# Two-layer graph network on one core: first layer with pair-wide vector work, five of eight pieces transposed by PE

## The edit

Marking, product and masking take two pieces (2048 columns) at a time; the mark grows to four banks of PSUM, and one transpose buffer in PSUM remains instead of two. PE transposes pieces 0, 2, 4, 6 and 7, the DMA engines 1, 3 and 5, with buffers of their own for the transposed parts (three and two places) instead of a common ring of four. Most stages stand one piece further ahead. A semaphore for each y buffer, raised by its store, is waited for where the buffer is next filled, instead of at the end of each block. ACT issues its copy for a DMA piece ahead of that for a PE piece. The loads, the exponential and the tail of a block stay as they are.

```diff
-    LOAD_AHEAD, SUM_AHEAD, SCALE_AHEAD, MASK_AHEAD = 20, 17, 16, 15
-    EXP_AHEAD, HIGH_AHEAD, LOW_AHEAD, DMA_AHEAD, PE_AHEAD, PSUM_LOW_AHEAD = 6, 5, 4, 3, 3, 2
-    HIGHS = 3
+    LOAD_AHEAD, SUM_AHEAD, SCALE_AHEAD, MASK_AHEAD = 21, 18, 17, 15
+    EXP_AHEAD, HIGH_AHEAD, LOW_AHEAD, DMA_AHEAD, PE_AHEAD, PSUM_LOW_AHEAD = 6, 6, 5, 4, 3, 3
+    BY_PE, BY_DMA = [0, 2, 4, 6, 7], [1, 3, 5]
+    PE_PLACES, DMA_PLACES = 3, 2
...
-        turned = [ctx.enter_context(nc.psum_tensor(f"turned{i}", [P, GROUP], F32)) for i in range(2)]
+        turned = ctx.enter_context(nc.psum_tensor("turned", [P, GROUP], F32))
-        absent = ctx.enter_context(nc.psum_tensor("absent", [P, GROUP], F32))
+        absent = ctx.enter_context(nc.psum_tensor("absent", [P, 2 * GROUP], F32))
...
             def store(r, off):
                 sp.wait_ge(y_ready, number(r, off) + 1)
                 sp.sem_inc(carried, 1)
                 sp.dma_start(y_rows[bass.ds(number(r, off) * P, P), :],
-                             y[:, off % SLOTS, :]).then_inc(y_stored, 16)
+                             y[:, off % SLOTS, :]).then_inc(y_free[off % SLOTS], 16)
...
                     if k == 1 and does(t, 0):
-                        sp.wait_ge(y_free, number(r, off) + 1)
+                        sp.wait_ge(y_free[off % SLOTS], 16 * uses(r, off))
...
-                        sp.wait_ge(masked, STEPS * number(r, o - 1) + kk + 2)
+                        sp.wait_ge(masked, PAIRS * number(r, o - 1) + kk // 2 + 1)
...
-                if does(t, -1):
-                    sp.wait_ge(y_stored, 16 * number(r, off))
-                    sp.sem_inc(y_free, 1)
...
-            def scale(r, off, t, k):
-                o, there, _ = ahead(off, t, k, SCALE_AHEAD)
...
-                elif k % 2 == 0:
-                    pool.wait_ge(pe_turned, PAIRS * number(r, off) + k // 2 + 1)
-                else:
-                    await_dma_turned(pool, r, off, k)
+            def scale(r, off, t, o, k):
...
+                else:
+                    last = max(i for i in BY_PE if i <= k + 1)
+                    pool.wait_ge(pe_turned, pe_piece(r, o - 2, last) + 1)
+                    if k + 1 in BY_DMA:
+                        await_dma_turned(pool, r, o - 2, k + 1)
                 pool.wait_ge(adj_summed, PAIRS * number(r, o) + k // 2 + 1)
-                pool.tensor_tensor(chunk(o + 1, k), chunk(o, k), scores[:, k * GROUP:(k + 1) * GROUP],
-                                   ALU.mult).then_inc(scaled, 1)
+                pool.tensor_tensor(chunk(o + 1, k, 2), chunk(o, k, 2),
+                                   scores[:, k * GROUP:(k + 2) * GROUP], ALU.mult).then_inc(scaled, 1)
...
                 for k in range(STEPS):
-                    scale(r, off, t, k)
                     o, there, kk = ahead(off, t, k, LOW_AHEAD)
-                    if there and kk % 2 == 1:
+                    if there and kk in BY_DMA:
...
+                    o, there, kk = ahead(off, t, k, SCALE_AHEAD)
+                    if there and kk % 2 == 0:
+                        scale(r, off, t, o, kk)
...
-                dve.tensor_scalar(absent[:, :], chunk(off, k), 0.0, MASKED, ALU.is_equal, ALU.mult
+                dve.tensor_scalar(absent[:, :], chunk(off, k, 2), 0.0, MASKED, ALU.is_equal, ALU.mult
                                   ).then_inc(marked, 1)
...
-                dve.tensor_tensor_reduce(chunk(off, k), chunk(off + 1, k), absent[:, :], 1.0, 2 * MASKED,
-                                         ALU.add, ALU.max,
-                                         step_max[:, u, k:k + 1]).then_inc(masked, 1)
+                dve.tensor_tensor_reduce(chunk(off, k, 2), chunk(off + 1, k, 2), absent[:, :], 1.0,
+                                         2 * MASKED, ALU.add, ALU.max,
+                                         pair_max[:, u, k // 2:k // 2 + 1]).then_inc(masked, 1)
...
             def turn(r, off, k):
-                m = PAIRS * number(r, off) + k // 2
-                pe.wait_ge(exp_done, m + 1)
-                if not static_below(r, m, 2):
-                    pe.wait_ge(lo_ready, m - 1)
+                pe.wait_ge(exp_done, PAIRS * number(r, off) + k // 2 + 1)
+                if not static_below(r, pe_piece(r, off, k), 1):
+                    pe.wait_ge(lo_ready, pe_piece(r, off, k))
```

More of the change, by code:

```diff
@@ L87, in attention_layer @@
         logits = sb("logits", [P, SLOTS, N], F32)
-        high = sb("high", [P, HIGHS, GROUP], F16)
-        wT_hi = sb("wT_hi", [P, RING, GROUP], F16)
-        wT_lo = sb("wT_lo", [P, RING, GROUP], F16)
+        high = sb("high", [P, len(BY_DMA), GROUP], F16)
+        dma_hi = sb("dma_hi", [P, DMA_PLACES, GROUP], F16)
+        dma_lo = sb("dma_lo", [P, DMA_PLACES, GROUP], F16)
+        pe_hi = sb("pe_hi", [P, PE_PLACES, GROUP], F16)
+        pe_lo = sb("pe_lo", [P, PE_PLACES, GROUP], F16)
         y = sb("y", [P, SLOTS, ROW], F32)
-        step_max = sb("step_max", [P, SLOTS, STEPS], F32)
+        pair_max = sb("pair_max", [P, SLOTS, PAIRS], F32)
         pair_exp_sum = sb("pair_exp_sum", [P, SLOTS, PAIRS], F32)
@@ L101, in attention_layer @@
         factor = sb("factor", [P, SLOTS], F32)
-        carrier = sb("carrier", [P, STEPS], F32)
+        carrier = sb("carrier", [P, PAIRS], F32)
         tail_carrier = sb("tail_carrier", [P, 1], F32)
@@ L108, in attention_layer @@
         x_all = logits[:, 1:3, :].rearrange("p a (t d) -> p (a t) d", d=D)
-        early = wT_lo[:, :, :].rearrange("p a j -> p (a j)").bitcast(F32)
+        early = dma_lo[:, :, :].rearrange("p a j -> p (a j)").bitcast(F32)
         h_row = early[:, 0:D]
@@ L155, in attention_layer @@
         low_ready = sem("low_ready")
-        dma_turned = [sem(f"dma_turned{i}") for i in range(RING)]
+        dma_turned = [sem(f"dma_turned{i}") for i in range(DMA_PLACES)]
         carried = sem("carried")
@@ L164, in attention_layer @@
         y_ready = sem("y_ready")
-        y_stored = sem("y_stored")
-        y_free = sem("y_free")
+        y_free = [sem(f"y_free{i}") for i in range(SLOTS)]
         X_PARTS = [(-3, 5), (-3, 7), (-2, 3), (-2, 5)]
@@ L194, in static_below, with dma_piece, pe_piece, dma_place @@
             return isinstance(r, int) and g < n
+        def dma_piece(r, off, k):
+            return len(BY_DMA) * number(r, off) + BY_DMA.index(k)
+        def pe_piece(r, off, k):
+            return len(BY_PE) * number(r, off) + BY_PE.index(k)
+        def dma_place(off, k):
+            return dma_piece(0, off, k) % DMA_PLACES
+        def pe_place(off, k):
+            return pe_piece(0, off, k) % PE_PLACES
+        def await_place(eng, r, off, k, kinds, places):
+            i = kinds.index(k) - places
+            back, i = divmod(i, len(kinds))
+            if not static_below(r, number(r, off) + back, 0):
+                eng.wait_ge(multiplied, STEPS * number(r, off + back) + kinds[i] + 1)
+                return True
+            return False
         def await_dma_turned(eng, r, off, k):
-            eng.wait_ge(dma_turned[k % RING], 32 * (2 * number(r, off) + k // RING + 1))
+            rounds = UNROLL * len(BY_DMA) // DMA_PLACES * r + dma_piece(0, off, k) // DMA_PLACES
+            eng.wait_ge(dma_turned[dma_place(off, k)], 32 * (rounds + 1))
         def chunk(off, k, n=1):
@@ L208, in high_place @@
         def high_place(off, k):
-            return high[:, (PAIRS * off + k // 2) % HIGHS, :]
+            return high[:, BY_DMA.index(k), :]
         block = ctx.enter_context(nc.Block())
@@ L215, in _ @@
         def _(sp):
-            sp.sem_inc(y_free, SLOTS)
+            for i in range(SLOTS):
+                sp.sem_inc(y_free[i], 16)
             def load(r, off, c):
@@ L244, in store @@
                 sp.dma_start(y_rows[bass.ds(number(r, off) * P, P), :],
-                             y[:, off % SLOTS, :]).then_inc(y_stored, 16)
+                             y[:, off % SLOTS, :]).then_inc(y_free[off % SLOTS], 16)
             def turn(r, off, k):
-                sp.wait_ge(low_ready, PAIRS * number(r, off) + k // 2 + 1)
+                sp.wait_ge(low_ready, dma_piece(r, off, k) + 1)
                 sp.sem_inc(carried, 1)
-                g = STEPS * number(r, off) + k
-                if not static_below(r, g, RING):
-                    sp.wait_ge(multiplied, g - RING + 1)
+                if await_place(sp, r, off, k, BY_DMA, DMA_PLACES):
                     sp.sem_inc(carried, 1)
-                for to, of in ((wT_hi, high_place(off, k)), (wT_lo, low_place(off, k))):
-                    sp.dma_start_transpose(to[:, k % RING, :].rearrange("p (t i) -> p t i", i=P), of
-                                           ).then_inc(dma_turned[k % RING], 16)
+                u = dma_place(off, k)
+                for to, of in ((dma_hi, high_place(off, k)), (dma_lo, low_place(off, k))):
+                    sp.dma_start_transpose(to[:, u, :].rearrange("p (t i) -> p t i", i=P), of
+                                           ).then_inc(dma_turned[u], 16)
```

(104 more changed lines are left out.)

## What the kernel has to compute

```python
def _L0_gnn_ref(inputs, adj, H_v):
    scores = jnp.squeeze(inputs @ H_v, -1)
    mask = adj != 0.0
    logits = jnp.where(mask, adj * scores[None, :], neg)
    m = jnp.max(logits, axis=1, keepdims=True)
    e = jnp.where(mask, jnp.exp(logits - m), 0.0)
    s = jnp.sum(e, axis=1, keepdims=True)
    return (e / jnp.where(s > 0, s, 1.0)) @ inputs

def _L1_gnn_ref(x, adj, W):
    A_hat = adj + jnp.eye(adj.shape[0], dtype=adj.dtype)
    d_inv_sqrt = jnp.sum(A_hat, axis=1) ** (-0.5)
    A_norm = d_inv_sqrt[:, None] * A_hat * d_inv_sqrt[None, :]
    return jax.nn.relu(A_norm @ (x @ W.T))

x = _layernorm(x + _L0_gnn_ref(x, adj, L0_gnn_H_v), axis=-1)
x = _layernorm(x + _L1_gnn_ref(x, adj, L1_gnn_W), axis=-1)
```

## The kernel as it stood

| | us |
|---|---|
| time before, median of 3 (3344.15 to 3356.65) | 3352.87 |
| profiled execution, its own time | 3353.98 |
| its span in the profile | 3352.2 |
| busy over the span: PE / DVE / ACT / POOL | 3063.2 / 2453.7 / 2128.7 / 1804.2 |
| busy in 0 to 100 us: PE / DVE / ACT / POOL | 5.15 / 78.59 / 60.15 / 51.10 |
| busy in 1840 to 1900 us: PE / DVE / ACT / POOL | 39.64 / 23.04 / 20.05 / 8.50 |

### Its profile

How to read it: one execution, slowest core, us unless ns; L and a number is a source line. 1 busy time by engine, 2 the same in 40 slices (tenths; PEclk the granted TensorE clock), 3 DMA queues, 4 the chain that set the end, 5 groups by cost and what they waited for, 6 DMA issues and landing times. The chain is left out here.

```text
span 3352.2 us, 51323 instructions
## 1 busy us (share of the span) xinstructions
PE 3063.2 (91%) x16644; PEld 2234.7 (67%) x16644; DVE 2453.7 (73%) x4415; ACT 2128.7 (64%) x2225; POOL 1804.2 (54%) x1078
## 2 busy tenths in 40 slices
PE   0798989899989898989899799999999999999998
PEld 0565555555555555555555588888888888888887
DVE  7999999899989998989998574455555445454444
ACT  5888888888888888888888454334344444444343
POOL 4999999999999999999998000000000000000000
PEclk9999999999999999999999899999999999999999
DMA  6899999999999999999998665555555555555553
GB/s 240 210 246 232 244 233 242 230 245 232 236 232 242 231 244 223 245 230 244 236 247 196 221 244 194 197 210 195 198 201 199 195 196 200 195 194 190 200 201 120
DMA packets 667782, 730.07 MB, mean 218 GB/s; under 512 B 551856, under 2 KB 601456, under 8 KB 601456
## 3 DMA queue, kind: packets, MB, share of 16 engines
q1 hardware_dynamic: 667504, 726.54, 75.2%
HBM read 575.28 MB, written 16.94 MB: 177 GB/s over the span
## 5 line engine op out<-in xcount | busy, mean ns | idle before, releaser
L570 PE MATMUL acc<-x_parts,wT_hi 128*128 128x512 f16 x4096 | 1378.2, 386 | 168.9 <-DMA wT_lo<-logits 148.8
L304 POOL TENSOR_TENSOR logits<-logits,scores 128x1024 f32<-128x1024 f32 x512 | 1215.5, 2399 | 95.8 <-ACT logits L339 72.8
L856 DVE TENSOR_TENSOR edges_lo<-edges,edges_hi 128x1024 fp32r<-128x1024 f32 x512 | 627.9, 1226 | 689.8 <-ACT edges_hi L779 688.8
L573 PE MATMUL acc<-x_parts,wT_lo 128*128 128x256 f16 x4096 | 1131.1, 276 | 0.6 <-issue 0.6
L779 ACT ACTIVATE edges_hi<-edges 128x1024 fp32r<-128x1024 f32 x512 | 543.0, 1061 | 853.9 <-PE a_acc L962 825.2
L570 PEld LDWEIGHTS acc<-x_parts,wT_hi 128*128 128x128 f16 x4096 | 405.7, 99 | 668.3 <-DMA wT_lo<-logits 174.8
L956 PE MATMUL a_acc<-edges_hi,support 128*128 128x512 f32 x2048 | 800.9, 391 | 20.4 <-DVE support L848 20.4
L959 PE MATMUL a_acc<-edges_lo,support 128*128 128x512 f32 x2048 | 797.7, 390 | 0.0
L962 PE MATMUL a_acc<-edges_hi,support 128*128 128x512 f32 x2048 | 797.6, 389 | 0.0
L748 POOL MEMSET passed<- 128x1 f16 x240 | 24.9, 104 | 1288.9 <-DMA edges<-in_adj_turned 1288.9
L439 DVE TENSOR_SCALAR absent<-logits 128x1024 f32<-128x1024 f32 x512 | 626.7, 1224 | 49.2 <-issue 31.4
(11 more groups left out here) (77 smaller groups left out, 1354.9 us busy)
## 6 DMA issues: line engine op xcount, KB each, us to landing
logits<-in_adj SPq DMA_DIRECT2D x256, 1024.0 KB, 5.3
edges<-in_adj_turned SPq DMA_DIRECT2D x256, 1024.0 KB, 4.6
y_rows<-y SPq DMA_DIRECT2D x64, 130.0 KB, 5.0
y_in<-y_rows SPq DMA_DIRECT2D x16, 520.0 KB, 3.9
x_again<-y_rows SPq DMA_DIRECT2D x16, 520.0 KB, 5.5
logits<-in_x SPq DMA_DIRECT2D x4, 2048.0 KB, 17.4
y<-in_x SPq DMA_DIRECT2D x64, 128.0 KB, 5.0
out<-y SPq DMA_DIRECT2D x16, 512.0 KB, 3.0
```

The costliest lines, as they stand in the source:

```text
L304: pool.tensor_tensor(chunk(o + 1, k), chunk(o, k), scores[:, k * GROUP:(k + 1) * GROUP], ALU.mult).then_inc(scaled, 1)
L570: pe.matmul(acc[off % 2][:, :], wT_hi[:, k % RING, tile], x_parts[:, j, :, :].rearrange("p a d -> p (a d)"), start=(j == 0), stop=(j == NB ...
L573: mm = pe.matmul(acc[off % 2][:, D:2 * D], wT_lo[:, k % RING, tile], x_parts[:, j, 0, :], start=False, stop=(j == NB - 1), skip_group_chec ...
L856: dve.tensor_tensor(low[:, k % RING, :], edges[:, k // 2 % PLACES, k % 2 * GROUP:(k % 2 + 1) * GROUP], high[:, k % RING, :].bitcast(F32), ...
```

## On the chip

The edit cost 1.7% of the run time.

| | us |
|---|---|
| before, median of the runs beside it (3341.02 to 3356.65) | 3348.51 |
| after, median of 4 (3403.46 to 3410.21) | 3406.96 |
| ratio, 95% interval | 1.0173 [1.0154, 1.0191] |
| span of the profiled execution after | 3405.3 |

What follows compares the result with a forecast made beforehand. The prediction took PE's 26.1 us a block in the first layer as the floor, with partly overlapping waits making 27.0 us; 0.8 x 64 = 51 us saved gave 3302 us, range 3250 to 3362.

Steps and rivals of the forecast that it cites:

- only swaps one copy for another: ACT, first layer: its work was taken as unchanged; it was busy 334 of 400 us before the change.
- ACT idles some 2 us between 6 and 7: First layer, single PSUM buffer: pieces 6, 7 and 0 follow each other through PE, ACT and DVE, leaving ACT this gap.
- The new waits that it allowed for: First layer: waits behind the single buffer and DMA transposes, partly overlapping, lift the block from 26.1 to 27.0 us.
- A floor of PE's 26.1 us: First layer: PE's 25.2 us a block plus 0.98 us for eight more transposes, the least a block can take.
- 27.0 us a block taken: First layer: block time after the change, floor plus partly overlapping waits; 0.8 x 64 = 51 us saved.
- the 27.8 that the forecast read from the number of products: First layer before: POOL makes 144 products in 500 us, eight to a row block, so 500/18 = 27.8 us a block.
- POOL set the pace: First layer before: POOL's 8 x 2.385 + 4 x 2.158 = 27.7 us a block, almost no idle time; DMA a close second.
- 25.2 us a block were forecast for it: POOL after the change, one low part fewer: 4 x 4.69 + 3 x 2.16 = 25.2 us a block.
- POOL's product of pieces 4 and 5 was to wait some 1 us for a DMA transpose: First layer: piece 5's transpose takes about 1.3 + 4.4 us, with only one 4.69 us product in between.
- The way to the other side: Single buffer: three pieces each wait 1 us behind wide DVE or ACT instructions; 29.1 us a block, about 3436 us; slower 0.12.

## Looking back

### Why the prediction was wrong

The forecast was 3302 us, faster; the changed kernel took 3406.96 us against 3348.51 before.

**The main cause.** The change puts ACT's sum of adj one piece further ahead (18 instead of 17). The sum covers two pieces at a time, so one piece moves it from the odd steps of a block's program into the even ones, where the exponential also stands. Between the copies of pieces 6 and 7, where a sum would otherwise run, ACT idles (2.98 us in the block whose timeline was read) until PE has turned piece 7 into the single PSUM transpose buffer, and PE waits 2.06 us for DVE to empty it of piece 6. The sum and the exponential, 1.9 + 2.0 us, then both run between the copies of pieces 7 and 0. From there ACT works almost without a pause until the copy of the next piece 6, so the time lost in the gap is not made up. Over 300 to 1500 us ACT idles 3.7 us a block ahead of the copy of piece 7, and 1.0 us with the sum put back. With that constant alone set back, the changed kernel took 3302.77 us, ratio to before 0.986 [0.983, 0.989]: 104 us of swing from one number, against a loss of 58 us. By the times at which the blocks' rows are stored, about 2 us of it lie in the start and the rest in the pace of the blocks, 26.5 us instead of 28.2.

**The step that failed.** The forecast said of ACT that it "only swaps one copy for another". That is true of its busy time, about 23 us a block before and after, and was the only thing summed; the place of its instructions in the order was left out. The forecast even named the gap, "ACT idles some 2 us between 6 and 7", but did not ask what had stood in it and where that goes. The new waits that it allowed for, behind the single buffer and the transposes, came to 0.9 us a block on top of PE's 26.1; they measured 2.1.

**A floor of PE's 26.1 us, with 27.0 us a block taken.** The floor nearly stands: with the sum put back, the row stores follow each other every 26.5 us (1809.26 less 163.86 us, over 62 blocks), and PE is busy for 1152.7 of 1200 us, 25.5 us a block. The changed kernel itself took 28.2 us a block by the same count, with PE busy for 25.9 of them. Of the 1.7 us between the two, 1.2 are idle time of PE and 0.4 a longer busy time, at a granted clock of 0.97 against 0.99. The kernel before took 27.6 us a block, not the 27.8 that the forecast read from the number of products, so 0.2 us a block more were counted as saved than there were. That the kernel with the sum put back took just the 3302 us forecast is in part chance: its blocks are faster than the 27.0 us taken, and its first row store comes 10.3 us later than before the change.

**POOL set the pace, and 25.2 us a block were forecast for it after the change.** This held, and came out a little better than forecast: the wide product takes 4.585 us (mean of all 256), not 4.69, so 4 x 4.585 + 3 x 2.15 = 24.8 us. POOL's share fell from 97% to 86%, and DMA's from 0.95 to 0.78 (700 to 1100 us). PE's wait for the transposes of the DMA engines in the kernel before, 300 to 1500 us, is gone from the large waits of the changed one:

```profile
PE acc L570 <- DMA wT_lo<-logits: 106.2, 69, 4.3
```

What of that the y semaphores bring was not tried by itself.

**POOL's product of pieces 4 and 5 was to wait some 1 us for a DMA transpose.** The wait is there, and larger, 133.2 us in 1200 us or about 3.1 us a block, but it costs next to nothing: with POOL's product alone put back, the wait for DMA goes, 168.5 us of waiting for ACT appear in its place, and the kernel takes 3397.74 us, ratio to before 1.014 [1.012, 1.017] against the changed kernel's 1.017 [1.015, 1.019].

**The way to the other side** that the forecast named was the single buffer, with 1 us of wait for each of three pieces behind wide DVE or ACT instructions: 29.1 us a block, 3436 us, slower having a chance of 0.12. The sign and the place were right: piece 0, turned by 1043.92 us, waits 2.3 us for ACT's copy behind the sum, the exponential and another copy. The block took 28.2 us, between the two sums. The single buffer is part of it: with a second transpose buffer (and a mark and mask of 1024 columns to make room for it), the sum still in its new place, the kernel took 3335.26 us; what the narrower mark and mask did to that was not tried apart. With one buffer and the sum put back it is faster still; whether a second buffer would bring more there was not tried. The wide DVE mark, named in the same breath, did not make the loss: the kernel with only the sum put back keeps it, and with DVE's low part moved ahead of the mark the changed kernel took 3477.68 us, 71 us more. The Trainium skill (Perfetto Trace Analysis, "Matmuls") says that independent groups should rotate through PSUM banks so that the emptying of one overlaps the next. The trace agrees as far as it goes: ACT's wait for PE fell from 78.4 to 12.9 us in 500 us with two buffers. The fastest run here has one.

**What the forecast left out: the start.** The first row store is issued 12.6 us later (166.16 against 153.56 us). One more sum must be done ahead of the first exponential, and it waits for a load; the exponential begins at 94.7 us instead of 84.8. That is the smaller part: with the sum alone put back the exponential begins at 87.6 us, yet the first store still comes at 163.86 us, and with the product alone put back at 166.2 us. With loads, sum and product all put back it came at 155.4 us, and the kernel took 3291.62 us. Whether the loads alone or the three together make up the difference was not tried.

### What to carry to other kernels

When stages stand at fixed distances in static programs, a distance is also a place in the order of its engine: for a stage that works on every second piece, one piece more moves it into the other kind of step. Before taking floors from busy times, write out each engine's order for one period, and see which long instruction stands between a producer and the one that empties its buffer; this matters most where a buffer has just become single. And a wait of an engine that is not full need not name a cause: POOL's 133 us here moved to another row when their releaser was taken away.

### What the runs showed of the hardware

In 800 to 1300 us one product of 2048 columns took 4.548 us on POOL against two of 2.385 us, and DVE's mark 2.292 us against two of 1.224 us, so one instruction fewer is worth 0.22 and 0.16 us. The DMA transposes of the high parts landed in 3.2 us (median) in the changed kernel and in the one with the sum put back, where the hardware queue took 76% and 82% of the DMA engines' time. They landed in 4.4 us in the kernel before (94.5%), but in 4.5 us with loads, sum and product all put back (84.0%), and in 3.5 us with piece 7 given back to the DMA engines (93.0%). How full the engines are does not order these times, and what does was not tried. The Trainium skill (PSUM — Partial Sum Buffer, "Engine vs sequencer instructions") calls the queues of ScalarE, VectorE and GpSimd strict FIFO. The trace agrees: ACT idled 2.98 us ahead of the copy of piece 7, until 1040.29 us, and for the last 0.7 us of them the sum that stands behind this copy in program order had its columns, by a load issued at 1034.61 us that landed 5.0 us later; ACT ran it only after the copy.
